# First attention: the causal mask of a diagonal score tile, by VectorE in place of TensorE

**Profiler page.** One profiled execution on the slowest core, in us unless ns is written; L12 is line 12 of the kernel. 1 busy time (PEld: TensorE's weight loads), 2 busy tenths in 40 slices (PEclk: granted clock), 3 DMA queues, 4 the chain that ended last, 5 costly groups with the idle time before them and its releaser, 6 DMA issues. The chain is left out here.

```text
span 1586.7 us, 26298 instructions
## 1 busy us (share of the span) xinstructions
PE 1468.9 (93%) x8162; PEld 1171.3 (74%) x8162; DVE 1321.6 (83%) x2170; ACT 1026.7 (65%) x1764; POOL 551.2 (35%) x508
## 2 busy tenths in 40 slices
PE   5699999959999669999999999999999999689897
PEld 4366566537878548888888888888888888567786
DVE  7877777558888749999999999999999999778796
ACT  5256556635555358878778887778887787355453
POOL 4211212130454234443355433454434540113442
PEclk9899999979999779999999999999999999889999
DMA  4500010020530395334443344443444531204600
GB/s 132 177 21 21 21 31 11 1 100 17 118 80 1 110 284 120 81 79 106 106 106 87 85 102 96 106 101 85 92 105 93 114 84 40 90 10 96 111 9 27
DMA packets 88769, 129.22 MB, mean 81 GB/s; under 512 B 9088, under 2 KB 63488, under 8 KB 88704
## 3 DMA queue, kind: packets, MB, share of 16 engines
q1 hardware_dynamic: 88224, 126.82, 33.2%
q0 software_dynamic: 480, 1.57, 0.5%
HBM read 46.40 MB, written 15.86 MB: 39 GB/s over the span
## 5 line engine op out<-in xcount | busy, mean ns | idle before, releaser
L253 ACT ACTIVATE ab_PTh<-PS 128x512 fp32r<-128x512 f32 x512 | 278.8, 598 | 150.0 <-PE PS L207 148.4
L259 DVE TENSOR_TENSOR ab_PTl<-PS,ab_PTh 128x512 fp32r<-128x512 f32 x512 | 329.1, 684 | 42.7 <-ACT ab_PTh L253 38.3
L233 DVE TENSOR_REDUCE ab_nmax<-PS 128x1 f32<-128x1024 f32 x256 | 310.9, 1215 | 10.1 <-PE PS L195 10.1
L239 ACT ACTIVATE ab_probs<-PS,ab_nmax 128x1024 f32<-128x1024 f32 x256 | 288.2, 1126 | 0.0
L207 PE MATMUL PS<-ident,ab_probs 128*128 128x128 f32 x2048 | 265.9, 273 | 0.5 <-DVE ab_PTl L259 0.3
L207 PEld LDWEIGHTS PS<-ident,ab_probs 128*128 128x128 f32 x2048 | 237.4, 140 | 27.7 <-issue 1.5
L193 PE MATMUL PS<-ab_K,ab_QS 128*128 128x512 f32 x512 | 223.9, 437 | 9.2 <-PEq L1251 7.0
L712 DVE TENSOR_REDUCE pa_NMP<-PS 128x4 f32<-128x512 f32 x288 | 179.1, 683 | 57.1 <-PE PS L592 56.2
L195 PE MATMUL PS<-ab_K,ab_QS 128*128 128x512 f32 x512 | 202.4, 395 | 0.0
L224 PE MATMUL PS<-ab_PTl,ab_V 128*128 128x512 f32 x512 | 201.4, 393 | 0.0
L683 ACT ACTIVATE ca_PT<-PS 128x1024 f32<-128x1024 f32 (+1 forms) x192 | 149.1, 810 | 80.8 <-PE PS L623 78.7
(11 more groups left out here) (210 smaller groups left out, 2601.6 us busy)
## 6 DMA issues: line engine op xcount, KB each, us to landing
e_cw<-cw SPq DMA_DIRECT2D x16, 1024.0 KB, 25.1
ab_K<-ab_rh SPq DMA_DIRECT2D x62, 256.0 KB, 4.3
ab_K<-ab_T SPq DMA_DIRECT2D x62, 256.0 KB, 5.1
ab_T<-ab_raw SPq DMA_DIRECT2D x120, 128.0 KB, 2.3
ab_VS<-v_b SPq DMA_DIRECT2D x16, 512.0 KB, 5.5
ab_QS<-ab_rh SPq DMA_DIRECT2D x31, 256.0 KB, 3.0
ab_QS<-ab_T SPq DMA_DIRECT2D x31, 256.0 KB, 3.7
e_W<-in_f_w SPq DMA_DIRECT2D x20, 384.0 KB, 6.2
```

The lines of the kernel that those rows point to most:

```text
L233: nc.vector.tensor_reduce(nmax[:, k % 4:k % 4 + 1], src, AX.X, ALU.max, negate=True).then_inc(A.max_ready, 1)
L239: nc.scalar.activation(prob[k % 2][:, 0:w], flat(bank(k))[:, 0:w], ACT.Exp, bias=nmax[:, k % 4:k % 4 + 1], scale=1.0, **kw).then_inc(A.p_r ...
L253: nc.scalar.activation(part(k, PTh, a, b), src(m, a, b), ACT.Copy).then_inc(A.ph_ready, 1)
L259: nc.vector.tensor_tensor(part(k, PTl, a, b), src(m, a, b), part(k, PTh, a, b), ALU.subtract).then_inc(A.pl_ready, 1)
```

**Starting point.**

| | us |
|---|---|
| median of 3 runs | 1593.27 (1592.76 to 1595.1) |
| the profiled execution | 1588.43 |
| its span in the profile | 1586.7 |
| TensorE (PE) busy, whole span | 1468.9 (93%) |
| VectorE (DVE) busy, whole span | 1321.6 (83%) |
| ScalarE (ACT) busy, whole span | 1026.7 (65%) |
| GpSimd (POOL) busy, whole span | 551.2 (35%) |
| stretch 170 to 200 us, in the first attention: PE busy | 29.71 of 30 |
| same stretch: DVE busy | 22.38 |
| same stretch: ACT busy | 17.95 |

**Reference program.**

```python
# x: (2, 1024, 128) float32
q, k = _rope(proj(W_q)), _rope(proj(W_k))      # (2, 16, 1024, 8)
v = proj(W_v)
scores = jnp.einsum('bhsd,bhtd->bhst', q, k) * ATTN_SCALE
causal = jnp.triu(jnp.ones((s, s), dtype=bool), k=1)
scores = jnp.where(causal, -jnp.inf, scores)
probs = jax.nn.softmax(scores, axis=-1)
out = jnp.einsum('bhst,bhtd->bhsd', probs, v)
return out.transpose(0, 2, 1, 3).reshape(b, s, e) @ W_o
```

**Modification.** On a diagonal tile TensorE no longer multiplies the identity with the mask. VectorE adds the mask (128 x 128, broadcast over the four heads) from memory (SBUF) to the scores in PSUM, writes the sum to one of two buffers in memory, releases the bank, and takes the maximum of that buffer. The other 28 tiles of a group are as before. GpSimd no longer copies the identity and the mask into the operand of the mask product.

```diff
-        mask4 = sb("mask4", [P, 2, C], f32r)
+        masked = [sb(f"masked{i}", [P, C], f32) for i in range(2)]
...
-                    nc.gpsimd.tensor_copy(mask4[:, 1, 0:P], ident[:, :]).then_inc(filled, 1)
-                    pool.wait_ge(filled, 9)
-                    nc.gpsimd.tensor_copy(mask4[:, 0, :].rearrange("p (a q) -> p a q", q=P),
-                                          mask[:, :].unsqueeze(1).broadcast_to([P, 4, P])).then_inc(filled, 1)
...
-                        if qt == kt:
-                            nc.tensor.matmul(o, mask4[:, 1, 0:P], mask4[:, 0, :], start=True, stop=False)
                         ins = nc.tensor.matmul(o.rearrange("p (i k) -> p i k", k=P), QB[G % 3][:, qt * P:(qt + 1) * P],
-                                               KZ[G % 3][:, :, kt * P:(kt + 1) * P], start=qt != kt, stop=True)
+                                               KZ[G % 3][:, :, kt * P:(kt + 1) * P], start=True, stop=True)
...
-                pe.wait_ge(filled, 11)
+                pe.wait_ge(filled, 9)
...
-                        nc.vector.tensor_reduce(NMP[G % 2][:, :, qt, kt:kt + 1], o4, AX.X, ALU.max,
-                                                negate=True).then_inc(m_free, 1)
+                        if qt == kt:
+                            mk = masked[qt % 2][:, :].rearrange("p (a q) -> p a q", q=P)
+                            nc.vector.tensor_tensor(mk, o4, mask[:, :].unsqueeze(1).broadcast_to([P, 4, P]),
+                                                    ALU.add).then_inc(m_free, 1)
+                            dve.wait_ge(m_free, m + 1)
+                            nc.vector.tensor_reduce(NMP[G % 2][:, :, qt, kt:kt + 1], mk, AX.X, ALU.max, negate=True)
+                        else:
+                            nc.vector.tensor_reduce(NMP[G % 2][:, :, qt, kt:kt + 1], o4, AX.X, ALU.max,
+                                                    negate=True).then_inc(m_free, 1)
...
-                dve.wait_ge(filled, 11)
+                dve.wait_ge(filled, 9)
```

**Effect.** New time over old: 1.021, so slower.

The changed kernel takes 1627.03 us (median of 4 runs, 1624.05 to 1629.49) against 1593.83 us before (median of 4 runs, 1592.76 to 1595.1): a ratio of 1.021, 95% interval 1.0198 to 1.0223, or 33.2 us slower. The forecast was 1626 us. The profiled execution took 1626.84 us, its span 1625.1 us. That of the kernel before took 1588.43 us, less than any of those four runs, so the two profiled executions differ by 38.4 us and not by 33.2. Beside the experiments the kernel before was run again, and two of those runs were slow (1890 and 3741 us) and don't enter the ratios.

A forecast was written before the change was run, and what follows sets the result against it. The prediction took VectorE's work plus its burst waits to bound the first attention. Additions of 43.6 us less 9 us in bursts gave +34.6, less 1 to 2 us for TensorE's refill: 1626 us, slower by 33, range 1611 to 1640.

The forecast's parts named there:

- VectorE sets the pace, though TensorE looks fuller: First attention's score tiles: lasts as long as VectorE's work plus burst waits, though TensorE is busy 29.71 us of 30 against 22.38.
- Had TensorE set the pace: First attention, strongest way to the other side: 64 x 0.22 = 14 us go, time 1579 us; chance of faster 0.04.
- The additions cost 43.6 us, less 9 us that fill waits in the bursts, which makes 34.6: First attention, VectorE: 64 additions of 0.68 us; full banks hold 0.38 us more work in each of 24 bursts.
- Taking the mask products away brings nothing, or 1 to 2 us: First attention: TensorE gains about 14 us but already waits for banks; only 1 to 2 us off for faster refill.
- Nothing behind the stage changes: Stages behind the first attention: the prediction gave them no term, so its sum left them unchanged.
- The sum: Whole kernel: 43.6 - 9 = +34.6 us, less 1 to 2 us, predicted 1626 us, slower by 33 us.

**Why the time came out as predicted, and which terms were off.**

The main cause, as it was forecast: 64 additions on VectorE's queue, which sets the length of the first attention: TensorE streams score tiles through three PSUM banks, and VectorE takes the maxima and empties the banks. With the addition alone put in and TensorE's mask products kept, the first attention ended 35.0 us later (334.9 to 369.9 us) and the kernel was slower by a ratio of 1.0208 (1.018 to 1.0236). With the products left out and no addition, the first attention ended 6.3 us earlier, and the kernel was no faster (1.0005, 0.9994 to 1.0017), because the untouched stages behind it took longer.

- *VectorE sets the pace, though TensorE looks fuller.* Right. After the opening wait of 6.3 us, nearly all of VectorE's waits for score products came with the 24 bursts of value products, in which TensorE writes no score tile: each of the longer ones, 1.8 to 3.3 us, ended about 1 us behind a burst. Outside the bursts TensorE waited for banks that VectorE had to empty. Had TensorE set the pace, leaving out the products without adding anything would have taken 14 us from the stage; it took 6.3, and the addition put in beside them would have cost the stage nothing; it cost 35.0.
- *The additions cost 43.6 us, less 9 us that fill waits in the bursts, which makes 34.6.* Right. Their busy time was 43.6 us, and the stage grew by 35.0 us with the products kept and by 34.1 us without them (328.6 to 362.7). VectorE's waits for score products fell by 11.8 us (56.2 to 44.4), and by 9.6 us (50.7 to 41.1). A second addition, on top of the first, still found 7.5 us to fill and cost 43.8.
- *Taking the mask products away brings nothing, or 1 to 2 us.* This term was mis-sized. Their removal brought 6.3 us of the first attention without the additions (334.9 to 328.6) and 7.2 us with them (369.9 to 362.7). Of the 7.2 us, 4.1 lie in the stream of score tiles (283.7 to 279.6), 1.4 ahead of it and 1.7 in the last part of the stage, where TensorE had a stretch at its lower clock; a second score product in place of each mask product cost the stage 4.0 us. With GpSimd's copies kept, the products alone made the stream 2.9 us longer (280.8 to 283.7), and without additions 5.9 us (244.6 to 250.5), so they were worth about 3 to 6 us. Most of that is VectorE's waiting: without the additions 5.5 of the 6.3 us, with them 3.3 of the 4.1 (44.4 to 41.1). Between tiles TensorE waits anyway; after a burst VectorE waits for TensorE, and by this reading a product there delays it.
- *Nothing behind the stage changes.* This step, which the sum took without saying so, missed. The second attention, untouched, lasts 844.1 to 845.6 us in the four profiles with 64 products more on TensorE, be they mask products or second score products, and 849.1 to 851.4 us in the four without. GpSimd's copies don't matter for it: with them kept and no products it took 850.6 us. The changed kernel lost 5.0 us there.
- *The sum.* That 33 us stood against 33.2 is in part luck. The forecast put all 33 us into the first attention. The profiles have 27.8 us there, because the missing products brought more than the 1 to 2 us that were taken off, and 10.6 us behind it: 5.0 in the second attention and 5.6 in the two experts stages, 38.4 us in all. The medians differ by 5 us less, as the profiled execution of the kernel before was 5.4 us faster than its median. The experts stages took 407.7 to 408.4 us together in three profiles with mask products and 410.9 to 413.4 in five without; the score product made twice, or GpSimd's copies kept, didn't bring that back, and no cause is shown for it.

TensorE's lower granted clock in the stream of score tiles (0.95 after, 1.00 before) goes with the additions: it was 0.96 with the addition put in and the products kept, 0.98 with neither products nor additions, and 0.88 with a second addition, where TensorE waited for VectorE longest. That it follows from TensorE's waiting is likely and not shown. Nor does it carry the result: a slower TensorE would keep VectorE waiting longer for score products, and those waits fell from 56.2 to 41.1 us; a small share, in how far they fell, isn't ruled out. What the clock costs could be seen in the last part of the stage alone, which took 32.8 us at a mean of 0.95 and 31.1 at 1.00.

**What to carry to other kernels.**

Work should move to the engine that waits for others, and the busy share doesn't name it: here, in a stretch of 30 us, VectorE at 75% set the pace and TensorE at 99% was waiting for the PSUM banks that VectorE empties. An operation taken from the other engine is still worth something where that engine is waited for, as after a burst of other work; its price is what it adds to the idle time of the engine that sets the pace. Compare the untouched stages of two profiles before a difference of spans is put down to the stage that was changed.

**What the runs showed of the hardware.**

An untouched stage can depend on TensorE instructions that lie far ahead of it: the second attention, which starts about 200 us behind the end of the first, took 844.1 to 845.6 us with 64 more products in the first, and 849.1 to 851.4 us without. The transfers of the instruction queue follow the same split, before first, after second (packets, MB, share):

```profile
q8 instruction: 35, 0.57, 0.2%
```

```profile
q8 instruction: 34, 0.56, 0.1%
```

It was 35 in all four profiles of the first kind and 34 in all four of the second. That the place of such a transfer is what delays the second attention was not tried and stays open. The delay arises in its first 60 us, while the values of all heads are being made. There TensorE waits for ScalarE to empty a bank (total us, times, longest us), before first, after second:

```profile
PE PS L1284 <- ACT ab_OT L1312: 3.7, 2, 3.2
```

```profile
PE PS L1285 <- ACT ab_OT L1313: 7.9, 3, 4.4
```

With the same wait at ScalarE's other buffer (ab_probs) it was 3.5 to 4.1 us in the four profiles of the first kind and 7.9 to 9.4 us in the four of the second. The Trainium skill ("Runtime: NRT & Kernel Launch", Instruction fetch mechanics) says that instructions are fetched in blocks of 16 KiB and that crossing a block is mostly hidden; the block agrees with 0.57 MB in 35 transfers, and whether these 5 us are an exception no run here shows.

On VectorE a wait for the operation just ahead costs time. Timeline of the changed kernel (start us, us, engine, line):

```profile
313.21 0.68 DVE L713 TENSOR_REDUCE pa_NMP<-PS 128x4 f32<-128x512 f32 x1
313.81 0.68 DVE L708 TENSOR_TENSOR pa_masked<-PS,pa_mask 128x512 f32<-128x512 f32 x1
314.52 0.69 DVE L711 TENSOR_REDUCE pa_NMP<-pa_masked 128x4 f32<-128x512 f32 x1
315.13 0.68 DVE L713 TENSOR_REDUCE pa_NMP<-PS 128x4 f32<-128x512 f32 x1
```

Operations of 0.68 us start 0.60 us apart, but the maximum that waits for the sum starts 0.71 us after it (0.71 to 0.73 in all 64 tiles), so a diagonal tile takes 1.31 us in place of 0.60. The Trainium skill ("VectorE: DVE Perf Modes", The DRAIN you can't avoid) says of eight chained copies that a semaphore after each cost nothing extra; here the measurement differs, by 0.11 us a wait.
